# Order of the bias product, the sixth projection and their takes in the spectral encoder layers

**Profile.** The page is one execution under the profiler, slowest core; times in us unless marked ns, Lnnn a source line. Parts: engine busy times, 40 slices in busy tenths (PEclk is TensorE's granted clock), DMA queues, the critical chain, the costliest instruction groups (busy, mean ns, idle before and its releaser), DMA issues. The chain is left out here.

```text
span 686.1 us, 9045 instructions
## 1 busy us (share of the span) xinstructions
PE 591.5 (86%) x3213; PEld 341.8 (50%) x3213; DVE 469.4 (68%) x1020; ACT 326.8 (48%) x515; POOL 95.5 (14%) x96
## 2 busy tenths in 40 slices
PE   3998799989688998799998478998989989897775
PEld 3443477866444555446666223554535445354434
DVE  2476465765748885544445789889898998982865
ACT  2334345533345554132221365776767767653640
POOL 1001222110164440100000200101101011000100
PEclk9999799999969999799999589999999999998657
DMA  8100000000030000410100600000000000000000
GB/s 312 12 0 0 1 1 2 1 1 1 1 93 1 1 2 2 155 28 20 31 15 1 181 0 0 1 1 1 0 1 0 1 0 1 0 0 1 1 0 32
DMA packets 11000, 15.50 MB, mean 23 GB/s; under 512 B 2768, under 2 KB 7760, under 8 KB 10704
## 3 DMA queue, kind: packets, MB, share of 16 engines
q1 hardware_dynamic: 10960, 14.97, 7.0%
HBM read 14.44 MB, written 0.52 MB: 22 GB/s over the span
## 5 line engine op out<-in xcount | busy, mean ns | idle before, releaser
L1592 PE MATMUL psum<-l_xnT,l_wqkv 128*128 128x512 f32 x96 | 51.6, 649 | 14.5 <-ACT l_q L1483 6.2
L1406 DVE TENSOR_TENSOR l_r<-l_r,l_t 128x1024 f32<-128x1024 f32 x48 | 57.2, 1220 | 0.1
L1406 DVE TENSOR_TENSOR l_t<-l_q 128x1024 f32<-128x1024 f32 (+1 forms) x32 | 55.5, 1753 | 0.4 <-ACT l_q L1483 0.4
L1313 POOL TENSOR_TENSOR rstd<-rstd,nhalf 128x4 f32<-128x4 f32 x16 | 24.5, 1532 | 213.1 <-DVE rstd L1350 213.1
L1078 ACT ACTIVATE m_sg<-psum 128x512 f32<-128x512 f32 x32 | 19.0, 597 | 59.4 <-PE psum L1176 59.4
L1483 ACT ACTIVATE l_q<-psum,l_cols 128x512 f32<-128x512 f32 x48 | 32.8, 683 | 26.0 <-PE psum L1592 26.0
L1112 DVE TENSOR_TENSOR m_fT<-m_sg,psum 128x512 f32<-128x512 f32 x32 | 21.9, 688 | 32.8 <-ACT m_sg L1078 32.8
L1175 PE MATMUL psum<-xT,m_wg 128*128 128x512 f32 x64 | 34.7, 625 | 1.5 <-DVE m_fT L1112 1.5
L1592 PEld LDWEIGHTS psum<-l_xnT,l_wqkv 128*128 128x128 f32 x96 | 17.5, 202 | 36.5 <-issue 22.9
L862 DVE TENSOR_REDUCE x_max<-psum 128x4 f32<-128x512 f32 x32 | 21.9, 686 | 18.0 <-PE psum L969 18.0
L1184 PEld LDWEIGHTS psum<-m_wd,m_fT 128*128 128x128 f32 x256 | 30.8, 192 | 6.7 <-issue 6.7
(11 more groups left out here) (263 smaller groups left out, 1273.9 us busy)
## 6 DMA issues: line engine op xcount, KB each, us to landing
l_wqkv<-in_lwqkv_dram SPq DMA_DIRECT2D x4, 384.0 KB, 5.1
m_wg<-in_mwg_dram SPq DMA_DIRECT2D x8, 128.0 KB, 2.3
m_wu<-in_mwu_dram SPq DMA_DIRECT2D x8, 128.0 KB, 2.5
m_wd<-in_mwd_dram SPq DMA_DIRECT2D x1, 1024.0 KB, 6.9
l_wf<-in_lwf_dram SPq DMA_DIRECT2D x4, 256.0 KB, 5.4
l_wm<-in_lwm_dram SPq DMA_DIRECT2D x1, 1024.0 KB, 8.2
xres<-in_x_dram SPq DMA_DIRECT2D x1, 512.0 KB, 3.6
p_wkT<-in_pwkT_dram SPq DMA_DIRECT2D x1, 512.0 KB, 4.1
```

Source lines behind the costliest of these rows:

```text
L1313: pool.tensor_tensor(S.rstd[:, h], S.rstd[:, h], S.nhalf[:, 0:HB], ALU.pow).then_inc(N.rstd, 1)
L1406: dve.tensor_tensor(out, x, y, op).then_inc(ham, 1)
L1592: pe.matmul(psum[:, Q_BANK[n]], wqkv[:, l, ORDER[n]], xnT[:, h], start=True, stop=True).then_inc(q_in, 1)
```

**Timings so far.**

| what | before |
|---|---|
| median time of 3 runs | 688.21 us |
| the profiled execution: its time, its span | 687.9 us, 686.1 us |
| TensorE busy, whole span | 591.5 us (86%) |
| VectorE busy | 469.4 us (68%) |
| ScalarE busy | 326.8 us (48%) |
| stretch 474.3 to 503.2 (one half step, 28.9 us): busy TensorE, VectorE, ScalarE | 26.91, 25.81, 20.37 us |
| granted TensorE clock, 386.0 to 416.5 | 0.81 |
| granted TensorE clock, 416.5 to 612.0 | 1.00 |
| ScalarE take of one projection (L1483), mean of 48 | 683 ns |
| one weight pass of a projection on TensorE (two to a product) | 0.43 us apart |
| TensorE idle before the fourth projection (L1592, at 478.68) | 0.78 us, released by a ScalarE take |

**Reference program.**

```python
def _attention(x, aw, ab, pw, pb):
    qkv = (x @ aw + ab).reshape(B, S, H, 3 * HD)
    q, k, v = jnp.split(qkv, 3, axis=-1)
    qk = _hamilton(_to_quaternion(q), _to_quaternion(k))     # x, diff, roll, cos(x)
    qkv_p = _hamilton(qk, _to_quaternion(v))
    f = jnp.fft.fftn(qkv_p.astype(jnp.complex64), axes=(-3, -2))
    out = jnp.fft.ifftn(f * _spectral_filter(S), axes=(-3, -2)).real
    a = out[..., 0] * (1.0 + 0.1 * _modulation(S))
    return a.reshape(B, S, E) @ pw + pb

def _layer(x, p):
    x = x + _attention(_layernorm(x, ln1w, ln1b), aw, ab, pw, pb)
    h = _layernorm(x, ln2w, ln2b)
    h = jax.nn.gelu(h @ fw + fb, approximate=False) @ mw + mb
    return x + h
```

**Patch.** In the layer stage, TensorE issues the bias product between the third and the fourth projection (it stood after the sixth), and the sixth projection after the reduction for the third cosine (it stood before the bias product). ScalarE takes the second norm before the fifth projection, and takes the sixth projection after the third cosine. VectorE's wait for the sixth take moves from before product step 13 to before product step 16. The warming products per half step go from two to one.

```diff
-WARM = 2
+WARM = 1
...
                         hamilton(u, 11, 12)
+                        dve.wait_ge(dif, u * 3 + 3)
+                        hamilton(u, 12, 15)
                         dve.wait_ge(q_out, u * NQ + NQ)
-                        dve.wait_ge(dif, u * 3 + 3)
-                        hamilton(u, 12, 16)
+                        hamilton(u, 15, 16)
                         dve.wait_ge(cosd, u * 3 + 3)
                         hamilton(u, 16, STEPS)
...
                         cosine(u, 1)
+                    if o is not None:
+                        take_norm(o, second_norm(o), LW2, LB2)
+                    if u is not None:
                         take_q(u, 4)
                     if o is not None:
-                        take_norm(o, second_norm(o), LW2, LB2)
                         switch(ACT.Gelu)
                         gelu(o)
                     if u is not None:
-                        take_q(u, 5)
                         turns(u, 2)
...
                         cosine(u, 2)
+                        take_q(u, 5)
...
                     if u is not None:
-                        project(u, 2, 4)
-                        reduce(u, 1)
-                        project(u, 4, NQ)
+                        project(u, 2, 3)
                     if o is not None:
                         bias(o, 1, 7)
+                    if u is not None:
+                        project(u, 3, 4)
+                        reduce(u, 1)
+                        project(u, 4, 5)
+                    if o is not None:
                         turn(o, hat2)
                         pe.wait_ge(x1, o + 1)
                         stream(o, 7)
...
                         stream(u, 4)
                         reduce(u, 2)
+                        project(u, 5, NQ)
```

**Forecast.** The prediction took VectorE's wait for the down products, set by Gelu and its table load, as the bound: 0.85 us in each of six half steps, 5.1 us, less 0.5 us lost, 4.6 us, giving 683.6 us, range 682.0 to 686.2.

**Effect.** Faster: a run takes 1.5% less time than it did.

The changed kernel took 678.47 us (median of 4 runs, 676.88 to 678.95) against 688.85 us before, measured beside it (687.16 to 689.73). The ratio is 0.9846, 95% interval 0.9826 to 0.9867: 1.5% faster, about 10.4 us.

A forecast was written before the change was run, and what follows sets the result against it.

The forecast's parts named there:

- VectorE's wait for the down products is what can be won, six times.: Layer stage: bringing the down products forward shortens a half step, up to VectorE's wait, about 2.4 us in each of six.
- The down products hang on Gelu and Gelu on its table load, so the gain is what the load gains, 0.85 us.: Layer stage, ScalarE: table load 0.85 us earlier shrinks VectorE's wait by as much in each of six half steps, 5.1 us.
- The norm take comes forward by about 1.55 us, the load by 0.85.: ScalarE, after the second normalisation's turn: norm taken at 482.5 to 483.3, table loaded at 484.0 instead of 484.85.
- The sixth projection takes the place of the dropped warming product at no cost, and its take just fits before the next norm take.: Layer stage: the moved sixth projection costs nothing on TensorE; its take fits between the cosine and the next norm take.
- 0.5 us lost in the last full half step to the late sixth take.: Last full half step: the sixth take lands at about 612.2, VectorE multiplies by it at 611.67, 0.5 us lost.
- The slower rival: the granted clock leaves 1.00.: Steady half steps: one warming product fewer drops the clock to 0.81, three slower half steps, about 695 us; chance slower 0.05.

**Why the prediction was wrong.**

The main cause of the measured gain of about 10.4 us: TensorE reaches the transposes of the second normalisation 1.80 us sooner in a half step of the layer stage, because the sixth projection (0.86 us) and the bias product (1.05 us) no longer stand before them (1.91 us together; the moved bias product starts the fourth projection 0.20 us later, which takes a part of it back), and everything down to the next unit's statistics on VectorE follows. The down products start 1.78 us sooner, VectorE's wait for them falls from 2.41 to 0.63 us, and six half steps go from 28.93 to 27.17 us, 10.5 us in all. With the bias product alone put back a half step was 0.96 us longer; with the sixth projection, its take and the second warming product put back, 0.82 us; together 1.78. The gain needs the rest of the change, too: with both moves kept but the fifth projection taken ahead of the norm as before, a half step was 0.54 us longer, while the same swap of takes alone, made in the kernel before, changed it by 0.02 us.

Point by point:

- *VectorE's wait for the down products is what can be won, six times.* Right. Its idle time there fell from 14.5 to 3.4 us, while the six half steps shrank by 10.5; the rest came back in small waits elsewhere. (Of the half steps only these six are 28.9 us long, not eight; the sum used six.)
- *The down products hang on Gelu and Gelu on its table load, so the gain is what the load gains, 0.85 us.* This is the step that failed. The Gelus do start right behind the load, but the down products did not hang on them. TensorE's eight passes of up products ran at an even 0.43 us and the first down product followed on them; the first Gelu, needed only by the seventh pass, came early enough. So the down products hung on the norm take. When the swap of two takes alone made the load 0.58 us later in the kernel before, the down products moved 0.04 us. When, in the changed kernel, the norm take was made 0.57 us later and the load left at its time, the half step grew by 0.54 us. The row that the prediction stopped at, a 1.28 us table load with the Gelus right behind it, shows what Gelu waits for, not what the products wait for.
- *The norm take comes forward by about 1.55 us, the load by 0.85.* Both were undersized: 1.80 and 1.24 us. The moved bias product delayed the cosine ahead of the norm take by 0.20 us, not 0.3 to 0.4, and the fifth take starts 0.67 us after the norm take although the norm take shows 0.76 us: these rows of ScalarE overlap by 0.09 us. The Trainium skill, ScalarE: Activation LUTs, section "What ACT_TABLE_LOAD costs", says that back-to-back ACTIVATEs overlap by about 93 ns; this trace agrees (478.15 + 0.76 is 478.91, and the next starts at 478.82).
- *The sixth projection takes the place of the dropped warming product at no cost, and its take just fits before the next norm take.* Right: the take ends at 491.36 and the norm take starts at 491.59. Dropping the warming product was needed: with two of them the half step was 27.38 us instead of 27.17, at a granted clock of 1.00 in both.
- *0.5 us lost in the last full half step to the late sixth take.* Not seen; last half step and tail together took 0.10 us more. The estimate came from the same 0.85 us: with the down products 1.78 us sooner the take ended 0.57 us before VectorE needed it. With the bias product put back, which makes the down products 0.95 us later, the wait did appear, 0.54 us long. The mechanism was right, its condition depended on the failed step.
- *The slower rival: the granted clock leaves 1.00.* It stayed at 1.00 in the six half steps, with one warming product and with two.

Put together: 6 x 0.85 - 0.5 = 4.6 us was forecast; 6 x 1.76 - 0.1 - 0.1 = 10.4 us came from the changed stage. The direction was right, the size less than half, and the time lay below the range. One thing is half right: the Gelu side became binding just as the change took its last spare time. With the table load another 1.50 us later the half step grew by 1.51 us. And the transposes now start 0.13 us after the second normalisation ends on VectorE (477.46 and 477.33), where it was 1.93 us before. So taking still more out of TensorE's queue ahead of them should win little more; that was not tried.

**What to carry to other kernels.**

Where two engines feed one product in turns, follow both chains to it and take the later one: the last thing on one engine's chain (here a table load) need not be what the other engine waits for. The pitch of the weight loads tells: an even pitch through the dependent one means that it was not waited for. Once a move has brought one chain forward, reckon the slack of the other anew, and judge small moves by the period of a repeated step, which repeats to 0.02 us within the run of the changed kernel, while whole times of one kernel scatter by up to 4.5 us (683.38 to 687.86 with the bias product put back).

**What the runs showed of the hardware.**

- A weight load 0.35 us late (released by Gelu 0.59 us behind the load ahead of it, where 0.24 is usual) cost the products 0.03 us. The Trainium skill, Perfetto Trace Analysis, section "Per-instruction lifecycle: what the profiler-reported window actually captures", says that TensorE's ends are estimated; no run here tests it. The 0.03 us rests on starts alone (up products to down products, 3.54 us after and 3.51 before).
- The same eight passes of up products in the last, unoverlapped MLP took 4.11 us in the changed kernel and 5.17 us with the sixth projection put back, at mean granted clocks of 0.87 and 0.68 from the first up product to the first down product. In the 2.75 us ahead of them, from the transposes on, the clock was 0.57 and 0.50 (0.50 is the lower of its two levels, 1.2 GHz). Stages whose code is the same thus moved by about 1 us between kernels. In the timelines, changed kernel:

```profile
610.91 4.11 PE L1635 MATMUL psum<-l_xnT,l_wf 128*128 128x512 f32 x8
```

and sixth projection back:

```profile
618.45 5.17 PE L1635 MATMUL psum<-l_xnT,l_wf 128*128 128x512 f32 x8
```

TensorE had been idle for 2.09 us before the transposes ahead of them in both; why the clock came back later in one is open.
